# Selective scan with a gating network: u formed from a PSUM copy of the turned x, in two halves

**Trace summary.** How to read it: one execution, slowest core, us unless ns; L and a number is a source line. 1 busy time by engine, 2 the same in 40 slices (tenths; PEclk the granted TensorE clock), 3 DMA queues, 4 the chain that set the end, 5 groups by cost and what they waited for, 6 DMA issues and landing times.

```text
span 1052.4 us, 11369 instructions
## 1 busy us (share of the span) xinstructions
PE 840.9 (80%) x2512; PEld 334.6 (32%) x2512; DVE 909.1 (86%) x912; ACT 683.5 (65%) x1093; POOL 876.7 (83%) x417
## 2 busy tenths in 40 slices
PE   3778887878878797886878878888887888788876
PEld 1233332423224232242423423233332423234221
DVE  5479798898889979898998978899899998989995
ACT  3565667667676766657766567676767677566653
POOL 3179798887989978798887979889897998879996
PEclk9988788889889888898988978899988999879997
DMA  2634627165361724627154380543717264362800
GB/s 62 178 112 120 200 55 217 39 161 158 83 201 38 224 81 107 178 65 233 46 143 141 89 237 17 172 122 95 239 45 202 62 176 123 79 205 55 249 22 20
DMA packets 67072, 132.91 MB, mean 126 GB/s; under 512 B 12392, under 2 KB 37864, under 8 KB 67056
## 3 DMA queue, kind: packets, MB, share of 16 engines
q1 hardware_dynamic: 67056, 132.74, 45.1%
HBM read 59.30 MB, written 6.29 MB: 62 GB/s over the span
## 4 chain that ended last, share of the span: by engine, by line
PE 34%; issue 22%; DVE 19%; ACT 16%; POOL 7%; DVEq 1%; POOLq 0%; ACTq 0%; SPq 0%; DMA 0%
DVE h L829 13%; PE y L918 9%; PE work L962 7%; ACT decay L567 6%; POOL ch L515 4%; PE work L952 4%; PE B_rep L907 3%; DVE h L807 2%; PE work L942 2%; PE work L938 2%; ACT h_hi L614 2%; ACT x_in L638 2%; PE work L956 2%; PE work L969 1%; POOL h L502 1%
## 5 line engine op out<-in xcount | busy, mean ns | idle before, releaser
L515 POOL TENSOR_TENSOR ch<-h,C_rep 128x1024 f32<-128x1024 f32 x256 | 610.3, 2399 | 123.0 <-DVE h L829 122.1
L829 DVE TENSOR_TENSOR_SCAN h<-decay,h 128x512 f32<-128x512 f32 x512 | 612.6, 1237 | 43.7 <-ACT decay L567 36.1
L567 ACT ACTIVATE decay<-d_rep,neg_A 128x512 f32<-128x512 f32 x512 | 346.8, 688 | 140.2 <-DVE h L829 137.0
L918 PE MATMUL y<-ch,gather 128*32 128x512 f32 x1024 | 275.4, 664 | 6.4 <-POOL ch L515 6.4
L807 DVE TENSOR_TENSOR h<-u_rep,B_rep 128x1024 f32<-128x1024 f32 x176 | 211.4, 1201 | 74.7 <-PE B_rep L907 70.3
L502 POOL TENSOR_TENSOR h<-u_rep,B_sb 128x1024 f32<-128x1024 f32 x80 | 189.4, 2367 | 35.4 <-DMA B_sb<-bc_rows 35.4
L962 PE MATMUL work<-h_hi,w 128*128 128x512 f32 x256 | 122.1, 477 | 17.8 <-DVE small L789 17.8
L907 PE MATMUL B_rep<-bc_parts,select 64*128 64x512 f32 x224 | 87.0, 469 | 51.2 <-DVE h L807 50.4
L962 PE MATMUL work<-h_lo,w 128*128 128x512 f32 x256 | 116.0, 453 | 0.0
L918 PEld LDWEIGHTS y<-ch,gather 128*32 128x32 f32 x1024 | 52.5, 118 | 198.5 <-issue 175.0
L591 ACT ACTIVATE h<-work,s_net 128x512 f32<-128x512 f32 x64 | 43.7, 683 | 72.6 <-PE work L962 72.6
(11 more groups left out here) (91 smaller groups left out, 620.5 us busy)
## 6 DMA issues: line engine op xcount, KB each, us to landing
d_rep<-delta SPq DMA_DIRECT2D x256, 128.0 KB, 3.1
u_rep<-u SPq DMA_DIRECT2D x256, 128.0 KB, 3.0
C_rep<-bc_rows SPq DMA_DIRECT2D x64, 512.0 KB, 4.3
B_sb<-bc_rows SPq DMA_DIRECT2D x32, 512.0 KB, 5.1
x_in<-in_x SPq DMA_DIRECT2D x8, 512.0 KB, 4.1
x_res<-in_x SPq DMA_DIRECT2D x8, 512.0 KB, 7.2
out<-x_res SPq DMA_DIRECT2D x16, 256.0 KB, 2.3
bc_rows<-bc SPq DMA_DIRECT2D x16, 128.0 KB, 2.5
```

The source lines that it names most:

```text
L515: pool.tensor_tensor(ch[:, s % NCG, :], h[:, s % NH, :], C_rep[:, t, :], ALU.mult)\
L567: act.activation(decay[:, k, :], d_rep[:, g, steps(s, k)[1]], ACT.Exp, scale=neg_A[:, d, at:at + 1])\
L829: dve.tensor_tensor_scan(into, a, into, initial, ALU.mult, ALU.add).then_inc(scanned[k], 1)
L918: last = pe.matmul(y[g * CH:(g + 1) * CH, cols(half)], gather[:], ch[:, m % NCG, cols(half)], start=False, stop=(s == UNITS - 1), skip_gro ...
```

**Old kernel.**

| what | value |
|---|---|
| median of 3 runs | 1057.3 us (1049.94 to 1057.79) |
| the profiled execution | 1054.26 us, its span 1052.4 us |
| granted TensorE clock, mean | 0.878 of full speed |
| VectorE (DVE) busy | 909.1 us, 86% of the span |
| GpSimd (POOL) busy | 876.7 us, 83% |
| TensorE (PE) busy, matmuls | 840.9 us, 80% |
| ScalarE (ACT) busy | 683.5 us, 65% |
| DVE scans, L829, x512 | 612.6 us, 1237 ns each |
| POOL products with C, L515, x256 | 610.3 us, 2399 ns each |
| DVE input terms, L807, x176 | 211.4 us, 1201 ns each |
| chain that ended last, by engine | PE 34%, issue 22%, DVE 19%, ACT 16%, POOL 7% |

**Reference program.**

```python
xn = _layernorm(x, axis=-1)
dbc = jnp.einsum('bld,nd->bln', xn, x_proj_w)
delta, Bm, Cm = jnp.split(dbc, [DT_RANK, DT_RANK + D_STATE], axis=-1)
delta = softplus(jnp.einsum('blr,dr->bld', delta, dt_proj_w) + dt_proj_b)
deltaA = jnp.exp(delta[..., None] * A)
BX = delta[..., None] * Bm[:, :, None, :] * xn[..., None]     # u = delta * xn
hs = associative_scan(a2 * a1, a2 * b1 + b2)                  # over the 1024 steps
y = jnp.einsum('blds,bls->bld', hs, Cm) + Dp * xn
out = x + (y + y_backward) * _silu(_L0_ffn_ref(xn, ...))
```

**Modification.** The turned x, xnT, lies in SBUF. Before, VectorE formed u as one product of delta and xnT, 128x1024, both in SBUF. After, TensorE multiplies the identity by a half of xnT (128x512, fp32) into a working bank, as a new background step "u", and VectorE multiplies the bank by the same half of delta. There are two such steps in a phase, in unit 10 for d = 1 and unit 27 for d = 0. u_ready now counts halves, and a bank used by "u" comes free when VectorE has made that half of u.

```diff
...
     ORDER = ((0, 1, 2, 3), (1, 0, 2, 3))
     U = UNITS
     body = [
-        (0, (9, 9, 9, 9), "net1", 2, 0), (0, (10, 10, 10, 10), "net1", 3, 0), (0, (11, 11, 12, 12), "net2", 0, 0),
+        (0, (9, 9, 9, 9), "net1", 2, 0), (0, (10, 10, 10, 10), "net1", 3, 0), (0, (10,), "u", 1, 0),
+        (0, (10,), "u", 1, 1), (0, (11, 11, 12, 12), "net2", 0, 0),
         (0, (13, 14), "net0", 1, 1), (0, (14, 15), "net0", 0, 1), (0, (15, 16), "net0", 2, 1), (0, (16, 17), "net0", 3, 1),
         (1, (17,), "turn", 0, 0), (1, (17,), "turn", 0, 1), (1, (18,), "delta", 0, 0), (1, (19,), "delta", 0, 1),
         (0, (20, 20, 20, 20), "net1", 0, 1), (0, (21, 21, 21, 21), "net1", 1, 1), (1, (21, 22), "BC", 0, 0),
         (0, (22, 22, 22, 22), "net1", 2, 1), (1, (23,), "log", 0, 0), (1, (23,), "log", 0, 1), (1, (24, 25), "BC", 0, 1),
-        (0, (25, 25, 25, 25), "net1", 3, 1), (0, (26, 26, 27, 27), "net2", 0, 1),
+        (0, (25, 25, 25, 25), "net1", 3, 1), (0, (26, 26, 27, 27), "net2", 0, 1), (1, (27,), "u", 0, 0), (1, (27,), "u", 0, 1),
         (1, (28, 29), "net0", 0, 0), (1, (29, 30), "net0", 1, 0), (1, (30, 31), "net0", 2, 0), (1, (31, U), "net0", 3, 0),
         (1, (U + 1,), "delta", 1, 0), (1, (U + 2,), "delta", 1, 1), (1, (U + 3, U + 4), "BC", 1, 0),
         (1, (U + 4, U + 4, U + 4, U + 4), "net1", 0, 0), (1, (U + 5, U + 6), "BC", 1, 1),
...
                 return h1_lo_ready, FM * (HALVES * b + half) + ORDER[half].index(arg) + 1
             if step == "net1":
                 return h2_ready, FM * (HALVES * b + half) + arg + 1
-            if step in ("delta", "BC", "log"):
-                return {"delta": z_taken, "BC": bc_ready, "log": log1p_ready}[step], \
+            if step in ("delta", "BC", "log", "u"):
+                return {"delta": z_taken, "BC": bc_ready, "log": log1p_ready, "u": u_ready}[step], \
                     HALVES * (2 * b + arg) + half + 1
             return {"turn": xnT_ready, "net2": net_out, "store": out_ready}[step], HALVES * b + half + 1
 
...
 
             def load_first_u(b, d):
 
-                after(sp, u_ready, 2 * b + d + 1)
+                after(sp, u_ready, HALVES * (2 * b + d + 1))
                 for g in range(2):
                     spread_block(u_rep, u, g, u_rep_loaded)
 
...
                         if s == AT["u_0"] + 1:
                             after(sp, delta_ready, 1)
                             spread_block(d_rep, delta, 0, d_rep_loaded)
-                            after(sp, u_ready, 1)
+                            after(sp, u_ready, HALVES)
                             spread_block(u_rep, u, 0, u_rep_loaded)
                             spread_block(d_rep, delta, 1, d_rep_loaded)
                             spread_block(u_rep, u, 1, u_rep_loaded)
...
             def softplus(b, d):
 
                 after(pool, log1p_ready, HALVES * (2 * b + d + 1))
-                after(pool, u_ready, 2 * b + d)
+                after(pool, u_ready, HALVES * (2 * b + d))
                 for g in range(BLOCKS):
                     after(pool, d_rep_loaded[g], 16 * SL * (2 * b + d))
                 pool.tensor_tensor(delta[:], small[:], pos[:], ALU.add).then_inc(delta_ready, 1)
...
                 after(act, work_full[bank], use + 1)
                 src = work[bank]
                 if step == "turn":
-                    after(act, u_ready, 2 * b)
+                    after(act, u_ready, HALVES * 2 * b)
                     act.copy(xnT[:, cols(half)], src[:]).then_inc(xnT_ready, 1)
                 elif step == "delta":
                     phase = 2 * b + arg
...
                     for p, b, step, arg, half, bank, use in sec.results(s, i):
                         if p in first_parts:
                             high_part(*first_parts.pop(p))
+                        if step == "u":
+                            continue
                         if step == "log":
                             bank_free(act, sec, i, p)
                             log_half(2 * b + arg, half, bank)
...
                 dve.scalar_tensor_tensor(out=small[:, cols(half)], in0=work[bank][:], scalar=-LOG_SLACK,
                                          in1=small[:, cols(half)], op0=ALU.add, op1=ALU.max).then_inc(log1p_ready, 1)
 
-            def delta_times_x(b, d):
+            def delta_times_x(b, d, half, bank, use):
                 after(dve, delta_ready, 2 * b + d + 1)
-                after(dve, xnT_ready, HALVES * (b + 1))
-                for g in range(BLOCKS):
-                    after(dve, u_rep_loaded[g], 16 * SL * (2 * b + d))
-                dve.tensor_tensor(u[:], delta[:], xnT[:], ALU.mult).then_inc(u_ready, 1)
+                if half == 0:
+                    for g in range(BLOCKS):
+                        after(dve, u_rep_loaded[g], 16 * SL * (2 * b + d))
+                after(dve, work_full[bank], use + 1)
+                dve.tensor_tensor(u[:, cols(half)], work[bank][:], delta[:, cols(half)], ALU.mult).then_inc(u_ready, 1)
 
             def input_term(b, s):
 
...
                     if s == AT["log1p_0"] and not now:
                         first_softplus()
                     for p, b, step, arg, half, bank, use in sec.results(s, i):
+                        if step == "u":
+                            delta_times_x(b, arg, half, bank, use)
                         if step == "log":
                             log1p(2 * b + arg, half, bank, use)
                     if s == AT["log1p_0"] and not now:
                         last_of_first_softplus()
-                    if s == AT["u_0"] and following:
-                        delta_times_x(i + 1, 0)
-                    if s == AT["u_1"] and now:
-                        delta_times_x(i, 1)
                     if s == AT["gate_y"] and now:
                         gate_y(i)
 
...
                     after(pe, xn_ready, HALVES * b + half + 1)
                     for j in range(TH):
                         last = pe.transpose(dst[:, j * P:(j + 1) * P], x_in[:, half * TH + j, :], ident[:])
+                elif step == "u":
+                    last = pe.matmul(dst[:], ident[:], xnT[:, cols(half)], start=True, stop=True)
                 elif step == "delta":
                     if arg == 0 and half == 0:
                         after(pe, xnT_ready, HALVES * (b + 1))
```

**Outcome.** The edit cost 0.92% of the run time.

The changed kernel took 1061.8 us (median of 20 runs, 1055.83 to 1065.02) where the kernel before took 1051.53 us (20 runs, 1045.03 to 1057.79). The ratio is 1.0092, 95% interval 1.0069 to 1.0115: slower by 0.9%, and 24.8 us above the forecast of 1037 us.

The account below looks back on a forecast made before the run. The prediction took VectorE to set the pace where the change acts. From 1057 us it subtracted 32 us freed on VectorE and added 12 us of waits from TensorE's matmuls, giving 1037 us, range 1020 to 1056 us.

Parts of the forecast that it names:

- The product of two SBUF operands waits until GpSimd's queue of ready products is empty, and both engines lose time: At u on VectorE: 16 products average 3354 ns, against 674 ns for 128x512 steps reading PSUM; GpSimd once idled 3.58 us.
- Nearly all of the 32 us lies on the path: At u on VectorE: removing 53.7 us and adding 32 half steps, 21.6 us, frees 32 us, nearly all shortening the kernel.
- 32 matmuls of TensorE, 24 us, half of which comes back: On TensorE ahead of the next B_rep: 32 added fp32 128x512 matmuls take 24 us; 12 us returns as waits.
- The row's 757 ns: Nearest profile row for TensorE, taken as the time of one fp32 128x512 matmul; 32 matmuls together 24 us.
- The held banks: The two working banks, held until VectorE reaches u, cost another 1 us in each of 16 phases, 16 us in all.
- the strongest way to the other side: In the units with the copies TensorE is tight: all 24 us return, held banks add 16 us, giving 1065 us.

**Why the prediction was wrong.**

The change made the kernel 0.9% slower, 1061.8 us against 1051.53 us, 1.0092 of before (1.0069 to 1.0115). Forecast had been 1037 us, 1.9% faster than the 1057.3 us of the three runs known then. The main cause is that the time saved in u was not on the path. In the steady batches VectorE saved 5.2 us each and waited 5.4 us more. With a u just as short, made from a PSUM bank of decay in place of x, so with no copy on TensorE and no bank held for it, the kernel was no faster than before either: 1054.81 us against 1044.3 us on the same chip, 1.0098 of it (1.0048 to 1.0148).

Two costs of the change itself come on top. The clearest in the trace is the working bank that is held until VectorE has read it: TensorE stands up to 2.9 us in front of a bank that VectorE has not yet read, the B_rep behind it comes late, and at that place VectorE waits 2.6 us per batch where it had waited for nothing. The other is the opening, where the first scan starts 6.9 us later.

Point by point:

- *The product of two SBUF operands waits until GpSimd's queue of ready products is empty, and both engines lose time.* Right that it waits, and that a product with one operand in PSUM doesn't: the mean of one fell from 3354 ns to two halves of 681 ns, 53.7 to 21.2 us in all. The Trainium skill, "SBUF — State Buffer", section "SBUF: two separate sides", says that VectorE with two SBUF inputs and GpSimd take a common pair of ports as an exclusive lock for a whole instruction. The trace agrees that they exclude each other. But the queue need not be empty: of the 15 products outside the opening 7 (3.90 to 6.85 us) ended only after a second or a third of GpSimd's 2.4 us products, and the other 8 (1.22 to 2.15 us) went ahead of GpSimd's next one. And GpSimd won nothing: it waited 122.1 us for scans before and 126.9 us after.
- *Nearly all of the 32 us lies on the path, because VectorE had no idle time before these products.* This is the step that failed. No idle time before an instruction says only that nothing held VectorE up earlier; it doesn't say that its next inputs would have been ready sooner. With u made short and TensorE left as it was, VectorE saved 5.2 us per batch in u and waited 5.2 us more, for B_rep in several units and for ScalarE's decay in others. Time that VectorE spent in u had been time in which TensorE and ScalarE caught up.
- *32 matmuls of TensorE, 24 us, half of which comes back.* Both numbers were off. The row's 757 ns is for one of the two passes of an fp32 matmul: the 32 copies are 64 passes, 34.3 us busy, and a pair of copies holds TensorE for 1.96 us. By that row the term would have been 48 us. Yet adding the copies without holding a bank made the kernel with the short u 7.9 us faster, 1046.94 against 1054.81 us. They cost 1.4 us per batch in unit 27 and gave more back in units that then ran at full clock.
- *The held banks.* They stood in the prediction only in the strongest way to the other side, 1 us in each of 16 phases. With the copies made in the same places but no bank held the kernel took 1046.94 us, against 1057.05 us with the banks held and the same opening: 10.1 us. With the copies cut to 8 columns and the banks still held it stayed at 1058.75 us. But with no copies and no banks at all it took 1054.81 us, and the runs of that kernel and of the one with held banks overlap. There the granted clock was lower (0.85 over the steady batches against 0.90). So the 10.1 us are what the held banks cost between these two kernels, and not a share of the loss that can be added to the others.
- *The opening.* The prediction did not see it. There GpSimd is idle and the old product took 1.23 us. The new one stood behind the B/C projections, and the first scan came 6.9 us late. The kernel before with only this part of the change took 1054.8 us where before took 1050.2, 1.0043 of it (1.0014 to 1.0073); the traces of the changed kernel with the new and with the old opening stay 5.5 us apart from the third batch on.

TensorE's clock is part of why small savings vanish here. From unit 3 to unit 6 the same 36 matmul passes took 11.6 us at a granted clock of 1.00 (2.4 GHz) and 13.9 us at 0.75 (half of the stretch at 1.2 GHz), and in four batches of the kernel before, side by side, each of the two came twice. With the short u alone every middle batch had the slow one. There TensorE had just waited 2.5 us for ScalarE. Filling that wait with dead matmuls gave a granted clock of 1.00, and two of the four runs took 1035.8 us. The Trainium skill, "TensorE: Matmul & The Clock Gate", section "HAM oscillation — how this bites in real kernels", describes loops in which waiting takes TensorE back to the low clock in every pass; the trace of the kernel with the short u alone agrees (0.75 in every middle batch). But the gap alone doesn't decide it: with the unheld copies the same 2.5 us of waiting stood in the same place, and the clock stayed at 1.00.

What stays open. The parts don't add up to the whole: short u with unheld copies 0.4%, the held banks 1.0%, the opening 0.4%, against 0.9% measured. Each kernel's loop meets the low clock in other units, so a part measured in one kernel is not worth the same in another. The kernel before varies too: its median was 1044.3, 1050.2 and 1051.53 us in three groups of runs, and its single batches took 122.8 to 129.0 us, so a ratio to the lowest of the three, as that of the short u alone, may overstate a loss; that it is no gain is safer. The intervals of the kernel after (to 1.0115) and of the one with the old opening (from 1.0084) overlap. And one and the same kernel took 1035.8 or 1057.5 us, for a reason that no trace here shows.

**What to carry to other kernels.**

A long instruction with no idle time before it is not yet time on the path. Look at when the engines that feed the next instructions are done, and take the saving to be what is left until the first of those waits. A copy through a shared bank can cost more than its matmul: in an engine that works in program order, everything behind the next use of that bank waits for the reader. Giving such a copy a bank that its reader frees at once, or putting it where the reader is ahead, would follow from this; no run here tried either. And look at the opening by itself, where the contention that a change removes may not exist.

**What the runs showed of the hardware that was not expected.**

- More TensorE work made a kernel faster: 15 more pairs of dead fp32 copies took its median from 1054.81 to 1046.94 us, with a granted clock in units 3 and 4 of 1.00 instead of 0.53 and 0.63.
- The loops settle. With the short u alone, batches 1 to 6 took 126.3 us each (126.25 to 126.30); with unheld copies 124.6 us each; with the gap filled 122.9 us each in a run of 1035.87 us, where two other runs of the same kernel took 1057.4 and 1057.5 us. With the banks held they took 124.5 and 128.1 us in turn.
- VectorE's product of two SBUF operands lost to GpSimd more than once: it lasted 6.85 us while three products of GpSimd, 2.4 us each, ran one behind the other.
